# Merging the first layer's five program blocks into one interleaved loop over heads

**Profiler page.** One profiled execution on the slowest core, in us unless ns is written; L12 is line 12 of the kernel. 1 busy time (PEld: TensorE's weight loads), 2 busy tenths in 40 slices (PEclk: granted clock), 3 DMA queues, 4 the chain that ended last, 5 costly groups with the idle time before them and its releaser, 6 DMA issues. The chain is left out here.

```text
span 1585.5 us, 28683 instructions
## 1 busy us (share of the span) xinstructions
PE 1138.3 (72%) x10132; PEld 799.5 (50%) x10132; DVE 1104.5 (70%) x2516; ACT 686.0 (43%) x1729; POOL 651.2 (41%) x897
## 2 busy tenths in 40 slices
PE   1744899999965403660787899999998999816640
PEld 1632566666644303560354566666666666616540
DVE  4554999999968624662666878887887777536634
ACT  0233665656532204540544555545555554315520
POOL 1031655655542470773222332334554442104770
PEclk9766999999997556775898999999999999957865
DMA  8470788888860128985498877545564444339968
GB/s 233 136 229 1 134 137 134 143 134 141 137 110 1 44 100 207 226 167 115 96 198 177 190 160 149 110 67 109 139 129 93 84 77 72 68 85 219 220 97 267
DMA packets 474073, 211.58 MB, mean 133 GB/s; under 512 B 353013, under 2 KB 471331, under 8 KB 473936
## 3 DMA queue, kind: packets, MB, share of 16 engines
q1 hardware_dynamic: 458864, 189.01, 57.2%
q0 software_dynamic: 15072, 20.81, 6.8%
HBM read 74.04 MB, written 54.64 MB: 81 GB/s over the span
## 5 line engine op out<-in xcount | busy, mean ns | idle before, releaser
L1827 ACT ACTIVATE p_<-s_ps_,nmax_ 128x512 f32<-128x512 f32 (+3 forms) x256 | 131.4, 525 | 116.0 <-DVE nmax_ L1912 115.9
L1278 ACT ACTIVATE p<-s_ps,nmax 128x512 f32<-128x512 f32 (+3 forms) x256 | 131.4, 525 | 102.9 <-DVE nmax L1320 102.9
L1398 POOL TENSOR_SCALAR p_hl<-p,rinv 128x512 f16<-128x512 f32 (+3 forms) x256 | 165.2, 645 | 22.0
L2109 POOL TENSOR_SCALAR p_hl_<-p_,rinv_ 128x512 f16<-128x512 f32 (+3 forms) x256 | 162.3, 634 | 22.1
L2107 POOL TENSOR_SCALAR rinv_s_<-rinv_ 128x4 f32<-128x4 f32 x64 | 15.6, 244 | 344.6 <-DVE rinv_ L1917 254.2
L1926 DVE SCALAR_TENSOR_TENSOR p_hl_<-p_,rinv_s_,p_hl_ 128x512 f16<-128x512 f32 (+3 forms) x256 | 139.5, 565 | 23.2 <-POOL p_hl_ L2109 23.2
L1333 DVE SCALAR_TENSOR_TENSOR p_hl<-p,rinv_s,p_hl 128x512 f16<-128x512 f32 (+3 forms) x256 | 142.2, 613 | 1.5 <-POOL p_hl L1398 1.5
L1709 PE MATMUL o_ps_<-pT_,v 128*128 128x512 f16 (+3 forms) x768 | 118.6, 306 | 26.5 <-DMA pT_<-p_hl_ 17.2
L1185 PE MATMUL s_ps<-kT,qT 128*128 128x512 f16 (+3 forms) x768 | 131.0, 300 | 8.4 <-ACT p L1278 8.4
L1695 PE MATMUL s_ps_<-kTh,qT_ 128*128 128x512 f16 (+3 forms) x768 | 129.2, 300 | 6.3 <-DVE kTh L1906 6.3
L1709 PEld LDWEIGHTS o_ps_<-pT_,v 128*128 128x128 f16 x768 | 72.7, 99 | 83.0 <-DMA pT_<-p_hl_ 20.2
(11 more groups left out here) (296 smaller groups left out, 2520.7 us busy)
## 6 DMA issues: line engine op xcount, KB each, us to landing
sums<-blank_sums SPq DMA_DIRECT2D x32, 512.0 KB, 4.9
rows<-blank_rows SPq DMA_DIRECT2D x8, 1386.0 KB, 10.1
gu<-gupT SPq DMA_DIRECT2D x48, 192.0 KB, 5.8
gu_<-gupT SPq DMA_DIRECT2D x48, 192.0 KB, 6.6
sums_sb<-sums SPq DMA_DIRECT2D x16, 512.0 KB, 5.5
y<-sums SPq DMA_DIRECT2D x16, 512.0 KB, 8.8
xs<-rows SPq DMA_DIRECT2D x12, 462.0 KB, 5.2
xs_<-rows SPq DMA_DIRECT2D x12, 462.0 KB, 5.4
```

The costliest lines, as they stand in the source:

```text
L1278: act.activation(p[par][:, Q_AT[i]:Q_AT[i] + cols], s_ps[:, Q_AT[i]:Q_AT[i] + cols], ACT.Exp, bias=nmax[par][:, i:i + 1], accum_out=total[ ...
L1398: pool.tensor_scalar(split_part(n, i, 0), p[par][:, Q_AT[i]:Q_AT[i] + (i + 1) * P], rinv[par][:, i:i + 1], P_SCALE, ALU.mult, ALU.mult).th ...
L1827: act.activation(p[par][:, Q_AT[i]:Q_AT[i] + cols], s_ps[:, Q_AT[i]:Q_AT[i] + cols], ACT.Exp, bias=nmax[par][:, i:i + 1], accum_out=total[ ...
L2109: pool.tensor_scalar(split_part(n, i, 0), p[par][:, Q_AT[i]:Q_AT[i] + (i + 1) * P], rinv[par][:, i:i + 1], P_SCALE, ALU.mult, ALU.mult).th ...
```

**Old kernel.**

| Stretch | What runs there | VectorE busy, us | TensorE busy, us |
|---|---|---|---|
| 0 to 160 us | preparation, first FFN, absorbed weights, norm and latent keys; the first scores come at the end | 77.2 | 76.8 |
| 240 to 280 us | attention, steady | 39.4 | 39.2 |
| 280 to 320 us | attention, steady | 40.0 | 40.0 |
| 485 to 570 us | second FFN, routing, and the first scatters | 59.9 | 34.5 |
| 570 to 610 us | the rest of the scatters, and the experts' first loads | 0.0 | 0.0 |

**Computes.**

```python
x = x + 0.5 * ffn(layernorm(x))            # ternary of x and of w, then x_q @ (w_q + rram).T
x = x + latent_attention(layernorm(x))     # causal softmax over 512 keys, 16 heads, 4 batches
x = x + 0.5 * ffn(layernorm(x))
x = x + 0.5 * moe(layernorm(x))            # top 8 of 48 experts, at most 96 rows an expert
# the second layer
x = x + attention(layernorm(x))
x = x + 0.5 * moe(layernorm(x))
```

**Patch.** The blocks of the first layer become one block, a loop of 86 iterations over 64 heads. The opening makes the weights and prepares batch 0 only. The norm, FFN, latent keys and routing of each other batch are spread over iterations of the loop as side items, on all engines; only what follows the last head of batch 3 comes behind the heads. The fills of the experts' DRAM buffers are issued one for each pair of heads, in the transposes' queue. Two buffers, not three, hold the transposed probabilities, and a pair's output product comes 4 iterations after its first head, not 6. Normalising the rows goes from VectorE to GpSimd. GpSimd still makes all high halves and VectorE all low halves, but VectorE's order in an iteration is another one: the first two low halves of head n-1, an output, the maxima of head n, the last two low halves of head n-1, the query projection of head n+2, the reciprocal of head n. The functions `prepare`, `absorbed_weights`, `load_absorbed`, `absorb`, `tiles` and `attention` are removed; `first` takes their place. In the second layer only the wait for the fills is split, into rows and sums.

```diff
...
+def first(nc, d, G, sem, sb, ps):
...
+    N = B * H
+    NP = N // 2
+    LAG, TB, RO = 4, 2, 3
+    END = N + 22
+    scale = (NOPE + ROPE) ** -0.5
+    order = (3, 2, 0, 1)
+    upto = {3: 1, 2: 3, 0: 3, 1: 4}
+    PIECES = 4
+    HPB = 4
...
+    def prep_at(b):
+        return H * b - 15
+
+    def post_at(b):
+        return H * b + H + LAG
+
+    def ln_step(job):
+        kind, b = job
+        return {IN: prep_at(b), MID: prep_at(b) + 5, OUT: post_at(b), END_: post_at(b) + 5}[kind]
...
+    def side_items(n):
+
+        items = []
+        for b in range(B):
+            a, r = n - prep_at(b), n - post_at(b)
+            if b:
+                if a == 3:
+                    items.append(("FT", (IN, b)))
+                if a == 4:
+                    items += [("FY", (IN, b), 0), ("FY", (IN, b), 1)]
+                if a == 8:
+                    items += [("turn", (MID, b), 0), ("turn", (MID, b), 1)]
+                if a == 9:
+                    items.append(("CKV", b))
+                if a == 13:
+                    items.append(("KT", b))
+            if r == 3:
+                items.append(("FT", (OUT, b)))
+            if r == 4:
+                items += [("FY", (OUT, b), 0), ("FY", (OUT, b), 1)]
+            if r == 8:
+                items += [("turn", (END_, b), 0), ("turn", (END_, b), 1)]
+            if r in (9, 11, 13):
+                items.append(({9: "logits", 11: "counts", 13: "live"}[r], b))
+        if 0 <= n < H // HPB:
+            items.append(("AV", n))
+        return items
+
+    banked = [("gate",), ("rot",), ("rope",), ("AQ", 0), ("FT", (IN, 0)), ("AQ", 1), ("FY", (IN, 0), 0), ("FY", (IN, 0), 1), ("AQ", 2),
+              ("turn", (MID, 0), 0), ("turn", (MID, 0), 1), ("AQ", 3), ("CKV", 0), ("KT", 0), ("Q", 0), ("Q", 1)]
+    opening = list(banked)
+    for n in range(END):
+        if n + 2 < N:
+            banked.append(("Q", n + 2))
+        banked += side_items(n)
+    bank_no = {item: i for i, item in enumerate(banked)}
...
+            sp.wait_ge(blank_made, 3)
+            for m in range(NP):
+                if m >= TB:
+                    sp.wait_ge(o_mm, m - TB + 1)
+                elif m == 0:
+                    sp.wait_ge(av_out, H // HPB)
+                    sp.wait_ge(kv_done, 1)
+                n = 2 * m + 1
+                for k, i in enumerate(order):
+                    sp.wait_ge(lo_dve, PIECES * n + k + 1)
+                    many = 4 * (i + 1)
+                    to = pT[m % TB].rearrange("p (c s) -> p c s", s=S)[:, 0:many, i * P:(i + 1) * P]
+                    sp.dma_start_transpose(to, p_hl[m % 2][:, 4 * Q_AT[i]:4 * Q_AT[i] + many * P]).then_inc(landed[m % TB], 16)
+                if m < BLANKS:
+                    fill_blanks(sp, d, G, 0, filled_rows, filled_sums, (m,))
+            sp.wait_ge(filled_sums, 16 * (BLANKS - 4))
...
+        @block.tensor
+        def _(pe):
...
+            for item in opening[3:]:
+                side(item)
+            for n in range(END):
+                if n % 2 == 0 and 0 <= n - LAG < N:
+                    outputs((n - LAG) // 2)
+                if n < N:
+                    scores(n)
+                if n + 2 < N:
+                    project(n + 2)
+                if n % 2 == 1 and 0 <= n - LAG - 1 < N:
+                    add_output((n - LAG - 1) // 2)
+                for item in side_items(n):
+                    side(item)
+        @block.scalar
+        def _(act):
...
+            def exps(n):
+                par = n % 2
+                if n >= 2:
+                    act.wait_ge(lo_dve, PIECES * (n - 1))
+                for i in order:
+                    act.wait_ge(max_ready, n * PIECES + upto[i])
+                    act.activation(p_tile(n, i), s_ps[:, Q_AT[i]:Q_AT[i] + (i + 1) * P], ACT.Exp,
+                                   bias=nmax[par][:, i:i + 1], accum_out=total[par][:, i:i + 1]).then_inc(exp_done, 1)
...
+            for n in range(END):
+                early(n)
+                if n % 2 == 0 and 0 <= n - LAG < N:
+                    outputs((n - LAG) // 2)
+                if n < N:
+                    exps(n)
+                if n + 2 < N:
+                    project(n + 2)
+        @block.vector
+        def _(dve):
...
+            def inverse(n):
+                dve.wait_ge(exp_done, (n + 1) * PIECES)
+                dve.reciprocal(rinv[n % 2][:, :], total[n % 2][:, :]).then_inc(rinv_ready, 1)
+
+            def p_low(n, ks):
+
+                if not 0 <= n < N:
+                    return
+                for k in ks:
+                    i = order[k]
+                    dve.wait_ge(hi_pool, PIECES * n + k + 1)
+                    dve.scalar_tensor_tensor(split_part(n, i, 1), p_tile(n, i), rinv_s[n % 2][:, i:i + 1], split_part(n, i, 0),
+                                             ALU.mult, ALU.subtract).then_inc(lo_dve, 1)
...
+            def late(n):
+                for b in range(B):
+                    a, r = n - prep_at(b), n - post_at(b)
+                    if b:
+                        if a == 0:
+                            measure((IN, b))
+                        if a == 2:
+                            quantise((IN, b))
+                        if a == 5:
+                            measure((MID, b))
+                        if a == 10:
+                            latent_stat(b)
+                        if a == 11:
+                            latent_scale(b)
+                        if a == 12:
+                            latent_low(b)
+                    if r == 0:
+                        measure((OUT, b))
+                    if r == 2:
+                        quantise((OUT, b))
+                    if r == 5:
+                        measure((END_, b))
+                    if r == 10:
+                        choose(b)
+                    if r == 12:
+                        place(b)
+                    if r == 14:
+                        weigh(b)
...
+            for n in range(END):
+                early(n)
+                p_low(n - 1, (0, 1))
+                if n % 2 == 0 and 0 <= n - LAG < N:
+                    outputs((n - LAG) // 2)
+                if n < N:
+                    maxima(n)
+                p_low(n - 1, (2, 3))
+                if n + 2 < N:
+                    project(n + 2)
+                if n < N:
+                    inverse(n)
+                if n % 2 == 1 and 0 <= n - LAG - 1 < N:
+                    add((n - LAG - 1) // 2)
+                late(n)
+        @block.gpsimd
+        def _(pool):
...
+            def normalise(job):
+                kind, b = job
+                q = ln_no[job]
+                pool.wait_ge(stat_ready, q + 1)
+                pool.tensor_tensor(rstd[:, :], var[:, :], minus_half[:, :], ALU.pow).then_inc(rstd_ready, 1)
+                if kind == END_:
+                    pool.iota(rows[b % 2][:, :, D + E:D + E + 1].bitcast(I32), pattern=[[P, TPB], [0, 1]],
+                              base=b * S, channel_multiplier=1).then_inc(ids_ready, 1)
+                else:
+                    before = [j for j in norms[:q] if j[0] != END_]
+                    if before and before[-1] in turn_no:
+                        pool.wait_ge(h_lo, turn_no[before[-1]] + 1)
+                    elif before:
+                        pool.wait_ge(q_ready, ffn_no[before[-1]] + 1)
+                pool.wait_ge(rstd_ready, q + 1)
+                for j in range(TPB):
+                    last = pool.tensor_scalar(normed(job)[:, j, :], tiles_x(b)[:, j], mv[:, j, 0:1], rstd[:, j:j + 1],
+                                              ALU.subtract, ALU.mult)
+                last.then_inc(h_ready, 1)
+
+            def low(job):
+                pool.wait_ge(h_hi, turn_no[job] + 1)
+                pool.tensor_tensor(h_parts[:, 1], normed(job), h_parts[:, 0], ALU.subtract).then_inc(h_lo, 1)
...
+            def scale_p(n):
+                par, m = n % 2, n // 2
+                pool.wait_ge(rinv_ready, n + 1)
+                if m >= 2:
+                    pool.wait_ge(landed[m % TB], 16 * PIECES * ((m - 2) // TB + 1))
+                pool.tensor_scalar(rinv_s[par][:, :], rinv[par][:, :], P_SCALE, None, ALU.mult)
+                for i in order:
+                    pool.tensor_scalar(split_part(n, i, 0), p_tile(n, i), rinv[par][:, i:i + 1], P_SCALE,
+                                       ALU.mult, ALU.mult).then_inc(hi_pool, 1)
...
+            for n in range(END):
+                early(n)
+                if n < N:
+                    scale_p(n)
+                late(n)
+                for b in range(B - 1):
+                    i = n - post_at(b) - 15
+                    if 0 <= i < 16:
+                        scatter(b, i)
...
-        with ExitStack() as c_first:
-            G["ffn_w"] = sb("ffn_w", [P, KD, 3, D], BF16, c_first)
-            G["hT"] = sb("hT", [P, KD, 2, T], F16, c_first)
-            with ExitStack() as c0:
```

(96 more changed lines are left out.)

1495 lines of the change are left out of this document (716 added, 779 removed).

**Predicted.** VectorE was taken to bound the attention loop, chains with idle engines the time before and behind it. Terms: -80 - 68 + 74 + 134 - 44 = +16 us, softened a little to 1596 us, range 1545 to 1640 us.

**After the run.** New time over old: 1.0389, so slower.

The kernel after the change takes 1652.56 us, the median of four runs (1650.62 to 1656.32), against 1590.9 us before. The ratio is 1.0389 (95% interval 1.0367 to 1.0410): it is slower. The profiled execution took 1652.97 us, with a span of 1651.2 us.

What follows compares the result with a forecast made beforehand.

Steps and rivals of the forecast that it cites:

- The ends: Before and behind the first layer's loop: first scores 80 us earlier, last scores to experts 81 instead of 149 us.
- Side work on VectorE: In the loop over heads: three batches' side work adds about 74 us on VectorE.
- The waits of the new order: VectorE in the loop: gaps about 1.15 us (first high half), 0.95 us (query projection); 134 us more over 64 heads.
- upper values: The predicted loop waits were called upper values, so the summed +16 us was softened a little.
- The fill by side work: In the loop: side work fills some 44 us of the 134 us more over 64 heads.
- GpSimd's added work: On GpSimd (Pool): its added work may cost a few us; no term in the sum.
- The forecast of slower: Whole kernel: the changed kernel is slower, chance 0.51; within 0.2%, 0.07.
- The other side: Loop: ScalarE and GpSimd run ahead, half the waits vanish or fill; only 105 us longer, about 1547 us; faster, 0.42.

**Why the direction was right and the size was not.**

**The main cause.** The merged kernel gains at both ends of the first layer and loses more in the loop over heads: 239.5 us there against 173.8 us gained elsewhere. In the loop VectorE has 74.9 us more work and 164.7 us more idle time. Most of the idle time comes with the new order of VectorE's instructions, in which the reciprocal that releases GpSimd stands just ahead of the first low halves, which need GpSimd's high halves, and in which only two short low halves stand between the maxima and the query projection, which needs ScalarE's half. (Each probability is stored as two f16 numbers, a high half and, as the rest, a low half.) With the order alone changed in the kernel before, 1593.7 us became 1747.0 us (one run), and VectorE waited 95.0 us for the high halves and 71.2 us for ScalarE's half of the query projection. In the merged kernel the same two waits are 142.8 us.

But the order is not alone. With the old order put back in the merged kernel it still took 1634.2 us, since TensorE then waited 80.0 us for transposed probabilities: the output product came too few iterations later for low halves made later. With one more iteration of lag, the distance from a pair's first head to its output product, it took 1614.6 us, and with the row normalisation moved from GpSimd to VectorE as well, 1571.3 us, 1.3% faster than before. Of these 81 us the order and the lag together bring 38 us with the normalisation on GpSimd and 50 us with it on VectorE; the normalisation brings 31 us in the new order and 43 us in the old one with the longer lag. The merging as such is thus a gain. The loss comes from three things together: the order, the lag that fits only this order, and GpSimd's normalisation standing in the heads' way. The change from three transposed buffers to two, and TensorE's lower granted clock, were not tested by themselves.

**The ends: right, a little too small.** The prediction took the first scores to come 80 us earlier; the first maxima came 80.6 us earlier. Behind the last scores it took 68 us off, 81 us instead of 149. It measured 77.3 us instead of 159.2, so 81.9 us went. The rest of the kernel became 11.3 us shorter, which it had not counted. These 26 us to the good hid a part of what it had too low in the loop.

**Side work on VectorE: right.** It took 74 us; VectorE's busy time in the loop rose by 74.9 us.

**The waits of the new order: right in kind, too small.** The prediction gave 1.15 us a head for the high half and 0.95 us for the query half, 134 us over 64 heads, and called these upper values. The new order alone made 166.2 us. By form, VectorE's instructions in the loop of that run (busy us, mean ns, idle before):

```profile
L1333 DVE SCALAR_TENSOR_TENSOR p_hl<-p,rinv_s,p_hl 128x512 f16<-128x512 f32 x63 | 48.0, 761 | 66.5 <-POOL p_hl L1400 66.5
L1314 DVE SCALAR_TENSOR_TENSOR qT<-a_ps,qT 128x512 f16<-128x512 f32 x63 | 43.6, 692 | 71.2 <-ACT qT L1269 71.2
L1333 DVE SCALAR_TENSOR_TENSOR p_hl<-p,rinv_s,p_hl 128x384 f16<-128x384 f32 x63 | 40.0, 635 | 28.5 <-POOL p_hl L1400 28.5
```

The wait for the first high half is 66.5 us, below the 74 us of the prediction, and the query half's 71.2 us is 10 us above its 61. The step that failed is that it took only the first high half to be waited for, with the second ready in time: that one cost 28.5 us. Right behind the reciprocal, the second high half (384 columns) runs beside VectorE's first low half and takes 1124 ns on GpSimd, where it took 585 ns before. At 585 ns it would, by the times of one head, have been ready 0.13 us before the first low half ended.

**The fill by side work, and GpSimd's added work: the other step that failed.** The prediction let the side work fill 44 us of the waits and granted GpSimd's added work only "a few us", with no term in the sum. The two waits sum to 142.8 us in the merged kernel against 166.2 us without side work, so the net fill was 23.4 us. The reason is on GpSimd: its normalisation takes 4.86 us for four tiles and holds up the high halves; VectorE waited up to 6.5 us for them. With the normalisation on VectorE the wait for the high halves fell from 75.8 to 30.8 us, the net fill was 67.2 us, more than the 44 us, and the kernel took 1621.6 us. The wait for the query half was hardly filled in either kernel (71.2 us without side work, 67.0 and 68.2 us with it), since most of VectorE's side work stands behind it in the iteration.

**Waits that the sum did not have.** Other waits of VectorE came to 26.1 us: 11.5 us for an output half, of which 9.8 us once, where TensorE waited 14.9 us for the first pair's transposes; 9.3 us for the FFN's products, 2.2 us for the latent norm, and smaller gaps. Together, 32.2 us of order waits, 20.6 us of missing fill and 26.1 us of others, less 4.2 us of idle time that was there before, are the 74.7 us by which the loop's idle time was put too low.

**The total.** The terms of the prediction add up to 16 us more, about 1606 us, and it then took 10 us off because its waits were "upper values". The order's waits were above them, so this step went the wrong way. The forecast of slower held; 1596 us with an upper end of 1640 us did not, against 1652.6 us.

**The other side: not met.** The prediction's case for faster was that ScalarE and GpSimd run ahead and half of the waits vanish or are filled. In VectorE's order as changed GpSimd cannot run ahead: the reciprocal releases it, and the next instruction of the heads' work needs its result. Only side work that happens to stand between them hides the wait.

**What to carry to other kernels.**

Put other work of an engine between the instruction that releases a neighbour and the one that needs the neighbour's answer; here one such swap, the reciprocal ahead of the query projection, was worth 41 us of 1653. When the order of one engine changes, set the lag of everything behind it anew: here the longer lag alone was worth about 12 us, the order alone about 20 us, and both together 38 us. Place side work by what waits behind it in an engine's queue, and not by how busy the engine is: here the normalisation was cheaper as 20 us on VectorE, the busier one, than as 60 us on GpSimd.

**What the runs showed of the hardware.**

GpSimd's high half took up to 1.9 times as long beside a VectorE instruction that reads two SBUF tensors. By form, GpSimd's high halves over the loop (busy us, mean ns, idle before), in the kernel before:

```profile
L1398 POOL TENSOR_SCALAR p_hl<-p,rinv 128x256 f16<-128x256 f32 x62 | 46.8, 755 | 5.6
L1398 POOL TENSOR_SCALAR p_hl<-p,rinv 128x384 f16<-128x384 f32 x63 | 36.8, 585 | 5.7
```

and with only the order changed:

```profile
L1400 POOL TENSOR_SCALAR p_hl<-p,rinv 128x384 f16<-128x384 f32 x63 | 70.8, 1124 | 5.7
L1400 POOL TENSOR_SCALAR p_hl<-p,rinv 128x256 f16<-128x256 f32 x63 | 30.1, 478 | 5.7
```

The same instruction takes 585 or 1124 ns. In one head of the run with only the order changed, it ran from 302.77 to 303.86 us, beside VectorE's first low half (302.71 to 303.49 us), which reads two SBUF tensors. In one head of the kernel before it ran from 302.02 to 302.61 us, beside the maxima, which read PSUM. With the order changed the 256-column one falls beside a low half no longer, and goes from 755 to 478 ns; the 128-column one now does, and goes from 539 to 760 ns. The Trainium skill, SBUF — State Buffer, in the section on SBUF's two separate sides, says that a GpSimd instruction that reads SBUF and a VectorE instruction with two SBUF inputs take a shared pair of ports as an exclusive lock for a whole instruction. The trace agrees in the direction and in which halves are slow, but not in the full size: waiting out the low half (0.78 us) would cost the second high half some 0.7 us here, and it took 1124 - 585 = 539 ns longer. No run here changed the overlap of the two engines and nothing else.

A normalisation of one 128x256 tile (one tensor, two scalars a row) took 1253 ns on GpSimd in the changed kernel. Moved to VectorE it took 409 ns in the fastest variant (old order, longer lag), a factor of 3.1, and 521 ns with the new order kept, a factor of 2.4:

```profile
L1319 POOL TENSOR_SCALAR h<-x_,mv,rstd 128x256 f32<-128x256 f32 x36 | 44.8, 1253 | 1.7 <-POOL rstd L1307 1.7
L1129 DVE TENSOR_SCALAR h<-x_,mv,rstd 128x256 f32<-128x256 f32 x36 | 12.4, 409 | 8.8 <-POOL rstd L1330 8.5
L1128 DVE TENSOR_SCALAR h<-x_,mv,rstd 128x256 f32<-128x256 f32 x36 | 16.5, 521 | 0.3
```

TensorE's granted clock over the loop was 1.00 before, where TensorE was busy 294.7 of 303.1 us, and 0.86 after, where it was busy 394.2 of 542.7 us. These are means over the loop; the levels are 1.00 (2.4 GHz) and 0.50 (1.2 GHz). With only the order changed it was 0.86 too, and in that run TensorE itself waited 111.0 us for ScalarE's exponentials. We read the lower clock as a consequence of such waits; what it cost the loop was not tested.
